# State scan and output stage of a delta-rule layer as one block, with the chunk products between the scan's steps

## The chip, the cores and the metric

The kernel runs on one core of a Trainium2 chip. The metric is the device time of one execution in microseconds (us); below, a time is either the median of several executions or one execution that the hardware profiler recorded.

## The reference, cut to what matters

The program is two transformer layers. The change is in the attention of the first, a gated delta rule over 2 sequences (batches) of 4096 tokens, 16 heads of 16 channels, 256 channels in all:

```python
def step(state, inp):                       # one token
    q_t, k_t, v_t, a_t, b_t = inp
    state = a_t[..., None, None] * state
    stored = jnp.einsum('bhij,bhj->bhi', state, k_t)
    delta = b_t[..., None] * (v_t - stored)
    state = state + jnp.einsum('bhi,bhj->bhij', delta, k_t)
    return state, jnp.einsum('bhij,bhj->bhi', state, q_t)
...
var = jnp.mean(out * out, axis=-1, keepdims=True)
out = (out * jax.lax.rsqrt(var + 1e-06) * rms_w).reshape(b, s, E)
x = x + ga * ((out * silu(h @ Wgate)) @ Wout)
```

The kernel works on chunks of 16 tokens. The state is carried from chunk to chunk, 256 chunks in each batch one after the other; what a chunk's tokens do to each other is a product of small blocks that needs no order. All arithmetic is float32.

## The kernel before, in words

A stage `build_delta_chunks` comes first and leaves in DRAM, for every token, the rows of `vw` (what the scan needs), `qkd` (the blocks of the products inside a chunk) and the gate before its silu (in `rows`). Then come the two stages that the change touches, each a block of its own; between two blocks all engines meet at a barrier and the semaphores are cleared. Within a block each engine has its own program, and they meet by semaphores.

**`build_state_scan`** goes over 32 tiles of 128 tokens (8 chunks) of both batches at once, so it has 256 steps `c`. In a step, for each batch: TensorE reads the state (`read_ps`, L1073, four matmuls of 128 rows by 32 columns); VectorE subtracts (`solved`, L1160); TensorE writes (`write_ps`, L1082, four matmuls of 16 by 64), onto what ScalarE has put there (the state times its decay, L1117); VectorE masks the sum into the new `state` (L1165). Every one of these waits for the one ahead. float32 matmuls run as two instructions each, so the 8 reads of a step are 16 in the trace. Between reads and writes, and between writes and the next reads, four of the eight steps of a tile also turn (transpose) a part of the next tile's `wq_rows` into `turn_ps` (L1058); ScalarE and VectorE copy it out (L1105, L1148) one step later. SyncE (SP) loads the next tiles, 20 DMAs each; GpSimd (POOL) issues 16 DMAs per tile that store `solved` to DRAM as `solved_u` and `solved_q` (L1039).

**`build_delta_outputs`** goes over the same tokens again in 32 pairs `m` of 128-token tiles. It loads `solved_u`, `solved_q` and `qkd` back, makes block pairs of `qkd` (ScalarE, L1356), multiplies them with `u` (`mix`, L1311: 128 matmuls of 32 by 32 with 16 columns, 256 instructions, per pair), adds `solved_q` (L1413), takes squares, sums, root and reciprocal per head, multiplies by that and by the gate's silu (L1364 to L1430), turns the result (L1321), projects it with `w_gated` (L1330), adds `x` (L1438) and stores `x1`. Program order in each engine is written by hand.

Of the kernel before, what the change touches and what calls it, by code (L numbers as in the profile page):

```python
# [937 lines left out]
def build_state_scan(nc, d, gamma_last):  # L938

    N = TILE_CHUNKS  # L940
    with ExitStack() as ctx:
# [13 lines left out]
        turn_ps = [ps(f"turn_ps{i}", [P, HALVES, 2 * P]) for i in both]  # L955
        read_ps = [ps(f"read_ps{b}", [P, 512]) for b in range(BATCH)]
        write_ps = [ps(f"write_ps{b}", [P, HALVES, 512]) for b in range(BATCH)]
        consts, cleared = map(sem, ("consts", "cleared"))
        rows_in = [sem(f"rows_in{i}") for i in both]
        wq_in = [sem(f"wq_in{i}") for i in both]  # L960
        out_done = [sem.from_zero(f"out_done{i}") for i in both]
        turned, wq_low, wq_high, gammas_ready = map(sem, ("turned", "wq_low", "wq_high", "gammas_ready"))
# [6 lines left out]

        vw_v = d["vw"].rearrange("(b i p) f -> b i p f", b=BATCH, p=P)  # L970
        vw_c = d["vw"].rearrange("(b i c t) f -> b i t c f", b=BATCH, c=N, t=CHUNK)
        PAIR = BATCH_TILES // 2
# [5 lines left out]
        TURN_AT, COPY_AT, TAKE_AT = 1, 2, 7  # L978
# [8 lines left out]

        sem.start()
        with nc.Block() as block:
            @block.sync  # L990
            def _(sync):
                sync.dma_start(ident[:, :], d["ident"]).then_inc(consts, 16)
                sync.dma_start(block_mask[:, :], d["block_mask"]).then_inc(consts, 16)
                sync.wait_ge(cleared, at(4))
# [6 lines left out]
                def load(tile, i):  # L1001
                    for b in range(BATCH):
                        for u in range(UNITS):
                            sync.dma_start(k_rows[i][rows_of(u), b, :, :],
                                           vw_c[b, bass.ds(tile, 1), :, :, 2 * DIM + unit_column(u):2 * DIM + unit_column(u) + WIDTH].rearrange("a t c f -> (a t) c f")).then_inc(rows_in[i], 16)
                            sync.dma_start(u_rows[i][rows_of(u), b, :, :],
                                           vw_c[b, bass.ds(tile, 1), :, :, unit_column(u):unit_column(u) + WIDTH].rearrange("a t c f -> (a t) c f")).then_inc(rows_in[i], 16)

                def tile_pair(ii, left):
                    for i in both:  # L1010
                        tile = ii * 2 + i

                        for b in range(BATCH):
                            sync.wait_ge(state_written[b], at((tile + 1) * N))
                        if left > 3 + i:
                            load_wq(tile + 3, 1 - i)
                        if left > 2 + i:
                            load(tile + 2, i)

                for i in both:  # L1020
# [4 lines left out]
                with sync.Fori(0, PAIR - 2) as ii:  # L1025
                    tile_pair(ii, 6)
                tile_pair(PAIR - 2, 4)
                tile_pair(PAIR - 1, 2)

            @block.gpsimd  # L1030
            def _(pool):
                def store(tile, i):
                    for b in range(BATCH):
                        pool.wait_ge(u_ready[b], at((tile + 1) * N))
                        for u in range(UNITS):
                            for a in range(2):
                                lines = slice(u * QUAD + a * CHUNK, u * QUAD + (a + 1) * CHUNK)
                                to = solved_v[a][b, bass.ds(tile, 1), :, :, unit_column(u):unit_column(u) + WIDTH].rearrange("a t c f -> (a t) c f")
                                pool.dma_start(to, solved[i][lines, b, :, :]).then_inc(out_done[i], 16)  # L1039

                with pool.Fori(0, PAIR) as ii:
                    for i in both:
                        store(ii * 2 + i, i)
                for i in both:
                    pool.wait_ge(out_done[i], PAIR * STORES)

            @block.tensor
            def _(pe):
                pe.wait_ge(consts, at(32))

                def turn(tile, i, pair, n, k):
# [3 lines left out]
                    if n >= 2 and k == 0:  # L1055
                        pe.wait_ge(wq_low, at(tile * SETS + n - 1))
                        pe.wait_ge(wq_high, at(tile * SETS + n - 1))
                    mm = pe.transpose(turn_ps[n % 2][:, k, 0:P], wq_rows[i][:, n // 2, n % 2, k * P:(k + 1) * P], ident[:, :])  # L1058
                    if k == HALVES - 1:
                        mm.then_inc(turned, 1)  # L1060

                def tile_pair(ii, more):
                    for i in both:
# [3 lines left out]
                        for c in range(N):  # L1067
                            turning = TURN_AT <= c < TURN_AT + SETS and (more or i == 0)
                            for b in range(BATCH):
                                pe.wait_ge(state_ready[b], at(tile * N + c + 1))  # L1070
                                for u in range(UNITS):
                                    k = u % HALVES
                                    mm = pe.matmul(read_ps[b][u * QUAD:(u + 1) * QUAD, 0:WIDTH], wq[i][:, b, u, c, :], state[b][:, k, :], start=True, stop=True, skip_group_check=True)  # L1073
                                mm.then_inc(state_read[b], 1)
                            if turning:
                                turn(tile + 1, 1 - i, ii + i, c - TURN_AT, 0)
                            for b in range(BATCH):
                                pe.wait_ge(decay_ready[b], at(tile * N + c + 1))
                                pe.wait_ge(u_ready[b], at(tile * N + c + 1))
                                for u in range(UNITS):  # L1080
                                    k = u % HALVES
                                    mm = pe.matmul(write_ps[b][side_of(u), k, 0:WIDTH], k_rows[i][rows_of(u), b, c, :], solved[i][rows_of(u), b, c, :], start=False, stop=True, skip_group_check=True)  # L1082
                                mm.then_inc(state_written[b], 1)
                            if turning:
                                turn(tile + 1, 1 - i, ii + i, c - TURN_AT, 1)
# [10 lines left out]
                with pe.Fori(0, PAIR - 1) as ii:  # L1096
                    tile_pair(ii, more=True)
                tile_pair(PAIR - 1, more=False)

            @block.scalar  # L1100
            def _(act):
                def copy_turned(tile, i, n):
# [3 lines left out]
                             turn_ps[n % 2][side_of(0), :, 0:P].rearrange("p k (c t) -> p k c t", c=N)).then_inc(wq_low, 1)  # L1106

                def tile_pair(ii, more):
                    for i in both:
                        tile = ii * 2 + i  # L1110
                        act.wait_ge(gammas_ready, at((tile + 1) * BATCH))
                        for c in range(N):
# [6 lines left out]
                            if COPY_AT <= c < COPY_AT + SETS and (more or i == 0):  # L1119
                                copy_turned(tile + 1, 1 - i, c - COPY_AT)  # L1120

                act.wait_ge(cleared, at(4))
                for n in range(SETS):
                    copy_turned(0, 0, n)
                act.wait_ge(primed, at(1))
                with act.Fori(0, PAIR - 1) as ii:
                    tile_pair(ii, more=True)
                tile_pair(PAIR - 1, more=False)

            @block.vector  # L1130
            def _(vec):
# [13 lines left out]
                def copy_turned(tile, i, n):  # L1145
# [3 lines left out]
                                    turn_ps[n % 2][side_of(HALVES), :, 0:P].rearrange("p k (c t) -> p k c t", c=N)).then_inc(wq_high, 1)  # L1149

                def tile_pair(ii, more):
                    for i in both:
# [4 lines left out]
                        for c in range(N):  # L1157
                            for b in range(BATCH):
                                vec.wait_ge(state_read[b], at(tile * N + c + 1))
                                vec.tensor_tensor(solved[i][:, b, c, :], u_rows[i][:, b, c, :], read_ps[b][:, 0:WIDTH], ALU.subtract).then_inc(u_ready[b], 1)  # L1160
                            if c == TAKE_AT and (more or i == 0):
                                take_gammas(tile + 1, 1 - i, tile)
                            for b in range(BATCH):
# [3 lines left out]
                            if COPY_AT <= c < COPY_AT + SETS and (more or i == 0):  # L1167
                                copy_turned(tile + 1, 1 - i, c - COPY_AT)
# [5 lines left out]
                with vec.Fori(1, PAIR - 1) as ii:  # L1174
                    tile_pair(ii, more=True)
                tile_pair(PAIR - 1, more=False)

# [6 lines left out]


def build_delta_outputs(nc, d):

    T = CHUNK
    Q = 4
    QUADS = TILES // Q  # L1190
    PAIRS_OF_TILES = TILES // 2
    BATCH_PAIRS = PAIRS_OF_TILES // BATCH
    EIGHTS = TILES // 8
    XS = 4
    with ExitStack() as ctx:
        sb = lambda name, shape: ctx.enter_context(nc.sbuf_tensor("do_" + name, shape, F32))
        ps = lambda name, shape: ctx.enter_context(nc.psum_tensor("do_" + name, shape, F32))
        sem = Semaphores(nc, ctx, "do_")
        both = range(2)
        ident = sb("ident", [P, P])  # L1200
        parity = sb("parity", [P, 2])
        w_out = sb("w_out", [P, HALVES, DIM])
        rms_w = sb("rms_w", [P, 1])
        ga = sb("ga", [P, BATCH, DIM])
        w_gated = sb("w_gated", [P, BATCH, HALVES, DIM])
        u = [sb(f"u{i}", [P, 2, DIM]) for i in both]
        read = [sb(f"read{i}", [P, Q, DIM]) for i in both]
        qkd = [sb(f"qkd{i}", [P, Q, DIM]) for i in both]
        gate = [sb(f"gate{i}", [P, 8, DIM]) for i in both]
        x = [sb(f"x{i}", [P, Q, DIM]) for i in range(XS)]  # L1210
        o = [sb(f"o{i}", [P, 2, DIM]) for i in both]
        squares = sb("squares", [P, 2, DIM])
        rms = sb("rms", [P, 2, 2 * HEADS])
        blocks = [sb(f"blocks{i}", [P, 2, HEADS, 2, T]) for i in both]
        oT = [sb(f"oT{i}", [P, 2, HALVES, P]) for i in both]
        mix_ps = [ps(f"mix_ps{i}", [P, 2, DIM]) for i in both]
        tr_ps = [ps(f"tr_ps{i}", [P, 2, HALVES, P]) for i in both]
# [1985 lines left out]
```

## Time and profile before

| | us |
|---|---|
| median of 3 runs | 3278.88 (3274.41 to 3279.36) |
| the profiled execution | 3282.24 |
| its span in the trace | 3280.6 |
| first `solved` of the scan to its last `state` | 743.44 to 1236.66 |
| first DMA of the output block, first sum in it | 1255.19, 1276.28 |
| last sum into `x`, first DMA of the block behind | 1530.04, 1538.69 |

Of the span TensorE is busy 75% (its weight loads 56%), VectorE 61%, ScalarE 41%, POOL 30%. Times in the trace are us from the span's start. PEclk is the clock granted to TensorE as a share of 2.4 GHz: 1.00 is 2.4 GHz, 0.50 is 1.2 GHz. PE rows are matmuls, PEld rows are the weight loads that go with them; a row with a count stands for so many instructions in a row, and its length is from the start of the first to the end of the last.

### The profile page before, as it was taken

To read this page: it belongs to the slowest core of one execution; us is meant where nothing else is said; L and a number is where in the kernel's file an instruction comes from. 1 tells how busy PE (TensorE), PEld (TensorE's weight loads), DVE (VectorE), ACT (ScalarE), POOL (GpSimd) and SP (SyncE) were. 2 spreads that over 40 slices of the span, in tenths; PEclk is the share of its full clock that TensorE was granted. 3 is DMA by queue.
4 is the path that set the end of the run, shared out by engine and by line. 5 is a ranking of instruction groups with operands and counts; after the bars stand their busy time and mean duration, and the time that the engine had idled before them with its cause. 6 is when DMAs were issued, how large, how long until landed. Compare 5 with 4: busy or idle time off the path is not lost. (4 is left out here: it accounts for less than half of the span.)

```text
span 3280.6 us, 107549 instructions
## 1 busy us (share of the span) xinstructions
PE 2459.2 (75%) x42112; PEld 1828.4 (56%) x42112; DVE 2007.2 (61%) x5362; ACT 1330.2 (41%) x3184; POOL 975.2 (30%) x1247
## 2 busy tenths in 40 slices
PE   7988886348888884664667488888887369999990
PEld 3555554335555553554343265555566269999980
DVE  3387987945666662454821377777776765555547
ACT  4766675225666663442500144444443002222223
POOL 1222232114555551111000222221221026666650
PEclk9999997555555555877867699999998579999995
DMA  3457787774444445655389312222221612222219
GB/s 130 164 196 265 252 323 266 262 260 101 106 102 100 104 88 154 201 184 176 131 335 391 100 68 85 93 93 84 89 93 63 234 37 85 89 83 83 51 34 310
DMA packets 349685, 497.36 MB, mean 152 GB/s; under 512 B 118780, under 2 KB 268559, under 8 KB 344808
## 3 DMA queue, kind: packets, MB, share of 16 engines
q1 hardware_dynamic: 258600, 272.99, 25.6%
q0 software_dynamic: 67584, 177.02, 16.7%
q10 hardware_dynamic: 23360, 45.69, 3.7%
q8 instruction: 61, 1.00, 0.1%
q14 instruction: 80, 0.66, 0.1%
HBM read 311.68 MB, written 190.46 MB: 153 GB/s over the span
## 5 line engine op out<-in xcount | busy, mean ns | idle before, releaser
L1117 ACT ACTIVATE ss_write_ps<-ss_state,ss_gammas 128x64 f32<-128x64 f32 x1024 | 263.3, 303 | 196.2 <-DVE ss_state L1165 196.2
L2884 PE MATMUL se_up_ps<-se_xT,se_w 128*128 128x128 f32 x2176 | 266.4, 276 | 0.0
L435 PE MATMUL dc_rows_ps<-dc_weights,dc_hT 128*128 128x512 f32 x512 | 260.9, 634 | 5.9 <-ACT dc_rows L581 5.6
L2892 PE MATMUL se_y_ps<-se_w,se_aT 128*128 128x256 f32 x1088 | 257.2, 379 | 0.0
L2884 PEld LDWEIGHTS se_up_ps<-se_xT,se_w 128*128 128x128 f32 x2176 | 255.1, 193 | 0.1
L2949 DVE COPY se_w<-mx_weights 128x2048 f32 x136 | 167.2, 1231 | 142.7 <-issue 130.2
L2847 POOL DMA_INDIRECT scratch_picked<-se_y,se_give x136 | 196.9, 1448 | 70.7 <-issue 55.0
L2841 POOL DMA_INDIRECT se_xs<-scratch_h,se_take x136 | 141.3, 1039 | 240.3 <-DVE se_take L2966 229.6
L1165 DVE TENSOR_TENSOR ss_state<-ss_write_ps,ss_block_mask 128x128 f32<-128x128 f32 x512 | 129.2, 291 | 135.2 <-PE ss_write_ps L1082 135.2
L1082 PE MATMUL ss_write_ps<-ss_solved,ss_k_rows 16*64 16x64 f32 x4096 | 180.4, 322 | 38.4 <-DVE ss_solved L1160 38.4
L1039 POOL DMA_DIRECT2D scratch_solved_u<-ss_solved x256 | 135.3, 529 | 246.1 <-DVE ss_solved L1160 179.5
L2892 PEld LDWEIGHTS se_y_ps<-se_w,se_aT 128*128 128x128 f32 x1088 | 196.4, 190 | 21.1
L1082 PEld LDWEIGHTS ss_write_ps<-ss_solved,ss_k_rows 16*64 16x64 f32 x4096 | 136.4, 208 | 94.1 <-ACT ss_write_ps L1117 62.0
L1073 PE MATMUL ss_read_ps<-ss_state,ss_wq 128*32 128x64 f32 x4096 | 167.8, 314 | 26.5 <-DVE ss_state L1165 25.8
L2395 POOL TENSOR_TENSOR wa_exps<-wa_exps,wa_nears 128x192 f32<-128x192 f32 x64 | 40.4, 632 | 453.0 <-ACT wa_one L2330 453.0
L2919 ACT COPY se_xT<-se_xt_ps 128x256 f32<-128x256 f32 x136 | 50.6, 372 | 281.3 <-PE se_xt_ps L2874 281.3
L2924 ACT ACTIVATE se_aT<-se_up_ps 128x512 f32<-128x512 f32 x136 | 81.2, 597 | 196.0 <-PE se_up_ps L2884 196.0
L1073 PEld LDWEIGHTS ss_read_ps<-ss_state,ss_wq 128*32 128x32 f32 x4096 | 105.0, 150 | 80.6 <-DVE ss_state L1165 77.1
L1160 DVE TENSOR_TENSOR ss_solved<-ss_u_rows,ss_read_ps 128x64 f32<-128x64 f32 x512 | 107.3, 220 | 60.3 <-PE ss_read_ps L1073 51.8
L1039 POOL DMA_DIRECT2D scratch_solved_q<-ss_solved x256 | 135.3, 529 | 14.1 <-issue 11.0
L2197 PE MATMUL wa_wide_ps<-wa_hT,wa_w_cols 128*128 128x512 f32 x256 | 137.1, 686 | 0.0
L435 PEld LDWEIGHTS dc_rows_ps<-dc_weights,dc_hT 128*128 128x128 f32 x512 | 92.2, 201 | 80.2 <-issue 66.5
(402 smaller groups left out, 5555.4 us busy)
## 6 DMA issues: line engine op xcount, KB each, us to landing
scratch_rows<-dc_rows POOLq DMA_DIRECT2D x64, 512.0 KB, 6.1
scratch_vw<-dc_out POOLq DMA_DIRECT2D x64, 512.0 KB, 5.9
ex_w<-in_w_all SPq DMA_DIRECT2D x32, 1024.0 KB, 19.9
dc_c_rows<-scratch_rows SPq DMA_DIRECT2D x64, 384.0 KB, 5.6
w_first<-in_w_all SPq DMA_DIRECT2D x24, 1024.0 KB, 19.2
ss_wq_rows<-scratch_vw SPq DMA_DIRECT2D x128, 128.0 KB, 2.3
scratch_picked<-wa_zeros ACTq DMA_DIRECT2D x32, 512.0 KB, 3.2
cb_y<-scratch_picked SPq DMA_DIRECT2D x32, 512.0 KB, 8.4
```

The lines of the kernel that those rows point to most:

```text
L435: mm = pe.matmul(to, hT[i][:, k, :], weights[:, k, columns], start=(k == 0), stop=(k == HALVES - 1), skip_group_check=True)
L1039: pool.dma_start(to, solved[i][lines, b, :, :]).then_inc(out_done[i], 16)
L1073: mm = pe.matmul(read_ps[b][u * QUAD:(u + 1) * QUAD, 0:WIDTH], wq[i][:, b, u, c, :], state[b][:, k, :], start=True, stop=True, skip_group_ ...
L1082: mm = pe.matmul(write_ps[b][side_of(u), k, 0:WIDTH], k_rows[i][rows_of(u), b, c, :], solved[i][rows_of(u), b, c, :], start=False, stop=Tr ...
L1117: ins = act.activation(write_ps[b][:, k, 0:WIDTH], state[b][:, k, :], ACT.Copy, scale=gammas[i][:, b, k, c:c + 1])
L1165: vec.tensor_tensor(state[b][:, :, :], write_ps[b][:, :, 0:WIDTH], block_mask[:, :].unsqueeze(1).broadcast_to([P, HALVES, WIDTH]), ALU.mul ...
L2197: mm = pe.matmul(bank[:, :], w_cols[:, which, k, m * P:(m + 1) * P], moving[:, k, 0:STEP], start=(k == 0), stop=(k == HALVES - 1))
L2841: pool.indirect_dma_start(xs[i % (2 * AHEAD)][:, :], None, d["h3"], bass.IndirectOffsetOnAxis(ap=take[i % (2 * AHEAD)][:, :], axis=0), bou ...
L2847: pool.indirect_dma_start(d["picked"], bass.IndirectOffsetOnAxis(ap=give[i][:, :], axis=0), y[i][:, :], None, bounds_check=PICKS * TOKENS ...
L2884: mm = pe.matmul(up_ps[i % 2][:, c * P:(c + 1) * P], w[i % (2 * AHEAD)][:, k * DFF + c * P:k * DFF + (c + 1) * P], xT[i % 2][:, k, :], sta ...
L2892: mm = pe.matmul(y_ps[i % 2][:, 0:DIM], aT[i % 2][:, c, :], w[i % (2 * AHEAD)][:, HALVES * DFF + c * DIM:HALVES * DFF + (c + 1) * DIM], st ...
L2949: vec.tensor_copy(w[i % (2 * AHEAD)][:, :], weights[:, bass.ds(expert, 1), :].rearrange("p a f -> p (a f)")).then_inc(w_ready, 1)
```

## The change

Both blocks become one, `build_scan_and_outputs`. The scan's steps stay what they are. `mix` of tile m (both batches) is cut into 14 pieces that stand in the two gaps of steps 0 to 6 of tile m+2: slot 0 is between reads and writes, slot 1 between writes and the next reads. A piece of `count` is `count` heads with 4 matmuls, 8 instructions, each. The turns stay in four pairs per tile, one in slot 1 of step c and one in slot 0 of step c+1, and are copied out in that step, between VectorE's subtraction and its mask; there is one `turn_ps` in place of two. The sums are in step 7, squares and norm in steps 0 to 3 of the tile behind it, on ScalarE and VectorE; the multiplications by norm and gate go to POOL, behind its stores. The gated rows of all 32 tiles stay on chip in `gate`, which is loaded (8 DMAs of 1 MB) and put through silu during tiles 0 and 1. The turns of the gated rows, the projection and the sum with `x` come behind the scan, tile by tile, with the last two tiles' `mix` and last three norms among them. `solved_u` and `solved_q` still go through DRAM.

```diff
+    MIX_LAST = (1, 6)
+    NORM_LAST = (1, 6, 10)
+    MIX_PIECES = {(0, 0): 3, (0, 1): 2, (1, 0): 1, (1, 1): 2, (2, 0): 1, (2, 1): 2, (3, 0): 1, (3, 1): 2, (4, 0): 1, (4, 1): 4, (5, 0): 3, (5, 1): 4, (6, 0): 3, (6, 1): 3}
...
             def _(sync):
+                def store_x(m):
+                    sync.wait_ge(x_ready, at(m + 1))
+                    sync.dma_start(unit_tiles(d["x1"], m), x[m % XS][:, :, :]).then_inc(x_out[m % XS], 16)
+                def load_x(m):
+                    if m >= XS:
+                        sync.wait_ge(x_out[m % XS], at(m // XS * 16))
+                    sync.dma_start(x[m % XS][:, :, :], unit_tiles(d["x"], m)).then_inc(x_in[m % XS], 16)
...
                 for i in both:
                     load_wq(i, i)
                     load(i, i)
+                load_gate(0)
+                load_qkd(0, 0)
                 sync.wait_ge(turned, at(SETS))
                 load_wq(2, 0)
+                for j in range(1, 4):
+                    load_gate(j)
...
             def _(pool):
+                        if has_unit(tile, 2):
+                            multiply(tile - 2, i)
...
             def _(pe):
                         for c in range(N):
...
+                            if turning and 1 <= c <= SETS:
+                                turn(tile + 1, 1 - i, ii + i, c - 1, 1)
+                            outputs_part(tile, i, ii, c, 0)
...
+                            if turning and c < SETS:
+                                turn(tile + 1, 1 - i, ii + i, c, 0)
+                            outputs_part(tile, i, ii, c, 1)
...
+                for m in range(BATCH_TILES):
+                    if m in MIX_LAST:
+                        mix(BATCH_TILES - 2 + MIX_LAST.index(m), MIX_LAST.index(m), PAIR, 0, BATCH * HEADS)
+                    if m + 1 < BATCH_TILES:
+                        turn_o(m + 1)
+                    project(m)
...
             def _(act):
+                def silu(e):
+                    if e % 4 == 0:
+                        act.wait_ge(gate_in[e // 4], at(16 * BATCH))
+                    act.activation(gate[:, 2 * e:2 * e + 2, :, :], gate[:, 2 * e:2 * e + 2, :, :], ACT.Silu).then_inc(silued, 1)
+                def outputs_part(tile, i, ii, c):
+                    if c == 0 and has_unit(tile, 3):
+                        square(tile - 3, 1 - i)
+                    if c == 3 and has_unit(tile, 3):
+                        root(tile - 3)
+                    if c in (5, 6) and has_unit(tile, 1):
+                        make_block(tile - 1, 1 - i, ii + i, c - 5)
+                    if isinstance(tile, int) and tile < 2:
+                        silu(tile * N + c)
...
             def _(vec):
+                def outputs_part(tile, i, ii, c, slot):
+                    if (c, slot) in ((1, 1), (2, 1)) and has_unit(tile, 3):
+                        reduce(tile - 3, c - 1)
+                        if c == 2:
+                            variances(tile - 3)
+                    if (c, slot) == (3, 1) and has_unit(tile, 3):
+                        invert(tile - 3)
+                    if c == 7 and has_unit(tile, 2):
+                        add(tile - 2, i, ii, slot)
```

How this stands on TensorE, in its program order. First the scan before, two turning steps of one tile: `ss_read_ps` are the reads, `ss_write_ps` the writes, `ss_turn_ps` the turns (x8 are the 8 matmuls of a group).

```order
L1073 MATMUL ss_read_ps<-ss_state,ss_wq 32x64 x8
L1058 MATMUL ss_turn_ps<-ss_ident,ss_wq_rows 128x128
L1082 MATMUL ss_write_ps<-ss_solved,ss_k_rows 64x64 x8
L1058 MATMUL ss_turn_ps<-ss_ident,ss_wq_rows 128x128
L1073 MATMUL ss_read_ps<-ss_state,ss_wq 32x64 x8
```

And now step 3 and the start of step 4 of a tile in the changed kernel, where `ss_row_ps` are the pieces of `mix` (x4 is one head's four matmuls).

```order
L1253 MATMUL ss_read_ps<-ss_state,ss_wq 32x64 x8
L1197 MATMUL ss_turn_ps<-ss_ident,ss_wq_rows 128x128
L1212 MATMUL ss_row_ps<-ss_u,ss_blocks 32x16 x4
L1263 MATMUL ss_write_ps<-ss_solved,ss_k_rows 64x64 x8
L1197 MATMUL ss_turn_ps<-ss_ident,ss_wq_rows 128x128
L1212 MATMUL ss_row_ps<-ss_u,ss_blocks 32x16 x8
L1253 MATMUL ss_read_ps<-ss_state,ss_wq 32x64 x8
L1197 MATMUL ss_turn_ps<-ss_ident,ss_wq_rows 128x128
L1212 MATMUL ss_row_ps<-ss_u,ss_blocks 32x16 x4
L1263 MATMUL ss_write_ps<-ss_solved,ss_k_rows 64x64 x8
L1212 MATMUL ss_row_ps<-ss_u,ss_blocks 32x16 x16
```

The pieces stand ahead of the next group of the scan in both gaps, so that group's weights are loaded behind them. Then the start of ScalarE's program in the scan, steps 0 and 1 of tile 0 in the changed kernel (`ss_gate` is the silu, `ss_write_ps` the decay).

```order
L1356 ACTIVATE ss_write_ps<-ss_state,ss_gammas 128x64 x4
L1334 ACT_TABLE_LOAD
L1334 ACTIVATE ss_gate<-ss_gate 128x1024
L1356 ACTIVATE ss_write_ps<-ss_state,ss_gammas 128x64 x4
L1299 COPY ss_wq<-ss_turn_ps 64x16x16
```

The silu of step 0 stands ahead of the decay of step 1.

## Rows read from the trace of the kernel before

**Rows 1.** Stretches: length, busy time of PE, PEld, DVE, ACT, POOL, PEclk, DMA, GB/s

```profile
743.40:1236.70 493.30, 431.86 (x8424) 286.06 (x8424) 298.47 (x1210) 299.85 (x1144) 262.74 (x498) 0.50 0.43 99
1255.20:1276.30 21.10, 4.13 (x278) 3.94 (x278) 0.02 (x1) 5.75 (x6) 4.76 (x6) 0.50 0.96 312
1306.00:1531.00 225.00, 152.06 (x7526) 130.78 (x7525) 109.39 (x199) 96.23 (x155) 26.29 (x34) 0.80 0.56 178
```

**Rows 2.** Timeline from the scan's first load to the block behind the outputs

```profile
732.45 0.33 SPq L998 DMA_DIRECT2D ss_wq_rows<-scratch_vw  x1
...
741.34 0.64 SPq L1006 DMA_DIRECT2D ss_u_rows<-scratch_vw  x1
...
743.44 0.35 DVE L1160 TENSOR_TENSOR ss_solved<-ss_u_rows,ss_read_ps 128x64 f32<-128x64 f32 x2 [4.59 <-DMA ss_u_rows<-scratch_vw]
...
1236.14 0.53 POOL L1039 DMA_DIRECT2D scratch_solved_u<-ss_solved  x1 [5.00 <-DVE ss_solved L1160]
1236.15 0.51 DVE L1165 TENSOR_TENSOR ss_state<-ss_write_ps,ss_block_mask 128x128 f32<-128x128 f32 x2 [0.48 <-PE ss_write_ps L1082]
...
1244.85 0.53 POOL L1039 DMA_DIRECT2D scratch_solved_q<-ss_solved  x1
...
1529.35 0.69 DVE L1438 TENSOR_TENSOR do_x<-do_x,do_y_ps 128x512 f32<-128x512 f32 x1 [1.04 <-PE do_y_ps L1330]
...
1538.69 0.34 SPq L1527 DMA_DIRECT2D tc_x<-scratch_x  x1
```

**Rows 3.** Timeline of the scan, weight loads: a plain step, then a turning one

```profile
990.48 0.42 PEld L1073 LDWEIGHTS ss_read_ps<-ss_state,ss_wq 128*32 128x32 f32 x16 [0.42 <-DVE ss_state L1165]
991.38 0.55 PEld L1082 LDWEIGHTS ss_write_ps<-ss_solved,ss_k_rows 16*64 16x64 f32 x16 [0.47 <-ACT ss_write_ps L1117]
992.30 0.41 PEld L1073 LDWEIGHTS ss_read_ps<-ss_state,ss_wq 128*32 128x32 f32 x16 [0.38 <-DVE ss_state L1165]
992.89 0.18 PEld L1058 LDWEIGHTS ss_turn_ps<-ss_ident,ss_wq_rows 128*128 128x128 f32 x1 [0.17 <-issue]
993.29 0.52 PEld L1082 LDWEIGHTS ss_write_ps<-ss_solved,ss_k_rows 16*64 16x64 f32 x16 [0.22 <-issue]
993.93 0.18 PEld L1058 LDWEIGHTS ss_turn_ps<-ss_ident,ss_wq_rows 128*128 128x128 f32 x1
994.33 0.42 PEld L1073 LDWEIGHTS ss_read_ps<-ss_state,ss_wq 128*32 128x32 f32 x16 [0.22 <-DVE ss_state L1165]
```

**Rows 4.** Timeline of the same turning step: ScalarE, VectorE and the reads' matmuls

```profile
992.28 1.03 ACT L1117 ACTIVATE ss_write_ps<-ss_state,ss_gammas 128x64 f32<-128x64 f32 x4 [0.84 <-DVE ss_state L1165]
992.30 0.66 PE L1073 MATMUL ss_read_ps<-ss_state,ss_wq 128*32 128x64 f32 x16 [0.19 <-DVE ss_state L1165]
...
993.85 0.50 DVE L1165 TENSOR_TENSOR ss_state<-ss_write_ps,ss_block_mask 128x128 f32<-128x128 f32 x2 [0.61 <-PE ss_write_ps L1082]
```

**Rows 5.** Timeline of the output block, weight loads of `mix` and of the turn behind

```profile
1277.83 1.80 PEld L1311 LDWEIGHTS do_mix_ps<-do_u,do_blocks 32*32 32x32 f32 x128 [4.87 <-issue]
...
1291.55 1.61 PEld L1311 LDWEIGHTS do_mix_ps<-do_u,do_blocks 32*32 32x32 f32 x113 [2.76 <-issue]
...
1293.20 0.71 PEld L1321 LDWEIGHTS do_tr_ps<-do_ident,do_o 128*128 128x128 f32 x4
```

**Rows 6.** The same block later: a pair's projection, a pair's turns, two pairs' projections

```profile
1400.58 3.11 PEld L1330 LDWEIGHTS do_y_ps<-do_w_gated,do_oT 128*128 128x128 f32 x8
...
1406.77 0.42 PEld L1321 LDWEIGHTS do_tr_ps<-do_ident,do_o 128*128 128x128 f32 x4
...
1525.58 3.32 PEld L1330 LDWEIGHTS do_y_ps<-do_w_gated,do_oT 128*128 128x128 f32 x16
```

**Rows 7.** Groups by line: busy us, mean ns of one, idle before them

```profile
L1372 ACT ACTIVATE do_gate<-do_gate 128x2048 f32<-128x2048 f32 x8 | 15.3, 1909 | 56.0 <-DMA do_gate<-scratch_rows 56.0
L1372 ACT ACT_TABLE_LOAD x8 | 10.3, 1283 | 0.1
...
L2382 POOL TENSOR_TENSOR wa_pT<-wa_qT,wa_pT 128x1024 f32<-128x1024 f32 x16 | 37.6, 2347 | 42.2 <-ACT wa_pT L2323 42.2
```

More of the change, by code:

```diff
@@ L977, in build_state_scan @@
         SETS = BATCH * 2
-        TURN_AT, COPY_AT, TAKE_AT = 1, 2, 7
+        TAKE_AT = 5
         def rows_of(u):
@@ L1030, in _ @@
+                sync.wait_ge(out_done[1], PAIR * STORES - STORES // 2)
+                load_solved(BATCH_TILES - 1, 1)
+                for m in range(BATCH_TILES):
+                    store_x(m)
+                    if m + XS - 2 < BATCH_TILES:
+                        load_x(m + XS - 2)
+                for i in range(XS):
+                    sync.wait_ge(x_out[i], at((BATCH_TILES - i + XS - 1) // XS * 16))
             @block.gpsimd
             def _(pool):
[L1032 to L1039, printed above, removed]
@@ L1054, in turn @@
                         pe.wait_ge(wq_in[i], at((pair + 1) * WQ_LOADS))
[L1055 to L1058, printed above, removed]
+                    if n >= 1 and k == 0:
+                        pe.wait_ge(wq_low, at(tile * SETS + n))
+                        pe.wait_ge(wq_high, at(tile * SETS + n))
@@ L1059, in turn, with mix @@
+                    mm = pe.transpose(turn_ps[:, k, 0:P], wq_rows[i][:, n // 2, n % 2, k * P:(k + 1) * P], ident[:, :])
                     if k == HALVES - 1:
                         mm.then_inc(turned, 1)
+                def mix(m, i, ii, first, end):
+                    if first == 0:
+                        pe.wait_ge(u_in[i], at(ii * 16))
+                        pe.wait_ge(blocks_ready, at(m + 1))
+                        pe.wait_ge(summed, at(m))
+                        pe.sem_inc(begun, 1)
+                    for nh in range(first, end):
+                        n, h = divmod(nh, HEADS)
+                        for j in range(4):
+                            tokens = slice(32 * j, 32 * j + 32)
+                            mm = pe.matmul(row_ps[tokens, n, h * HEAD:(h + 1) * HEAD], blocks[i][tokens, n, h, :, :].rearrange("p c t -> p (c t)"),
+                                           u[i][tokens, n, h * HEAD:(h + 1) * HEAD], start=True, stop=True, skip_group_check=True)
+                    if end == BATCH * HEADS:
+                        mm.then_inc(mixed, 1)
@@ L1062, in tile_pair @@
+                def outputs_part(tile, i, ii, c, slot):
+                    if (c, slot) in MIX_SLOTS and has_unit(tile, 2):
+                        mix(tile - 2, i, ii, *MIX_SLOTS[c, slot])
                 def tile_pair(ii, more):
@@ L1173, in _ @@
                 tile_pair(0, more=True)
-                with vec.Fori(1, PAIR - 1) as ii:
+                gate_weights()
+                tile_pair(1, more=True)
+                with vec.Fori(2, PAIR - 1) as ii:
                     tile_pair(ii, more=True)
                 tile_pair(PAIR - 1, more=False)
+                for m in range(BATCH_TILES):
+                    if m in NORM_LAST:
+                        n = NORM_LAST.index(m)
+                        reduce(BATCH_TILES - 3 + n, 0)
+                        reduce(BATCH_TILES - 3 + n, 1)
+                        variances(BATCH_TILES - 3 + n)
+                        invert(BATCH_TILES - 3 + n)
+                        if n < BATCH:
+                            for half in range(BATCH):
+                                add(BATCH_TILES - 2 + n, n, PAIR, half)
+                    add_x(m)
 BATCH_TILES = SEQ // P
```

501 lines of the change are left out of this document (232 added, 269 removed).

## The prediction

> **What bounds the kernel now.** I read the stretches first, then the timeline where the two blocks begin and end, then the timeline inside single steps. The scan lasts 493.2 us from its first `solved` to the end of its last `state` (743.44 to 1236.66), 15.4 us a tile; from there to the first DMA of the block behind it are 302.0 us more (to 1538.69), which hold the last stores, the barrier and the whole output block [rows 2]. In the scan TensorE shows 88% busy (431.86 of 493.30 us) at a granted clock of 0.50, and no other engine over 61% [rows 1]. But a busy engine isn't the bound here: a step is a ring of waits. In the plain step the reads' weights start at 990.48, the writes' at 991.38 and the next reads' at 992.30, each row ended by VectorE or ScalarE [rows 3]. So reads to writes takes 0.90 us, writes to reads 0.92, together 1.82. In the turning step the same way takes 0.99 and 1.04, together 2.03, and now the turn stands ahead: its weights start 0.59 us after the reads' and 0.64 after the writes', and the next group's 0.40 behind that [rows 3]. These three numbers, 0.59, 0.64 and 0.40, price everything that is put into a gap.
>
> **What is removed.** The 302.0 us behind the scan. Nothing of it is on the path of the scan, so all of it is to be had, less what comes in its place.
>
> **What comes behind the scan now.** 32 tiles of turn and projection, one after the other on TensorE. A pair's four turns take 0.42 us of weight loads, two projections 3.32 (1.66 each), both at the high clock [rows 6]: 2.1 us a tile, 67 us. At the low clock a projection alone takes 3.11 [rows 6] and the turns 0.71 [rows 5]. I take the high one: between 1306 and 1531 the granted clock averaged 0.80 in a block that stalled often [rows 1], and here TensorE has its next tile ready. Copies, sums and DMAs of a tile lie under it: VectorE's sum takes 0.69 us [rows 2], and 512 KB in and out per 2.1 us are 250 GB/s, under the 312 that the queues moved when full [rows 1]. Add two `mix` in one piece (2 x 1.80 for each, at the low clock 7 us together [rows 5], less at the high one: 5), some 4 us until the clock rises, 4 for the last sum and three norms that hold VectorE: 80 us. From the last sum to the next block 8.65 us (1530.04 to 1538.69 [rows 2]) stay. Sum 88.7, so 213 us are saved behind the scan.
>
> **What comes ahead of the steps.** SP issues 40 DMAs for tiles 0 and 1 at 0.468 us (19 steps from 732.45 to 741.34 [rows 2]), then the first gate load, at 752. These are 2.1 MB; at 312 GB/s [rows 1] 6.7 us, landing at 759. ScalarE waits for them in step 0 of tile 0, ahead of the decay of step 1, which would otherwise start near 745 (the first `solved` at 743.44 and most of a step's second half). So step 1 is some 15 us late; its table load (1.28 us [rows 7]) lies in that wait. The other 15 silus take about 1 us each (1.91 for twice as much [rows 7]) beside 1.03 us of decay [rows 4] and a copy; that fills the step and adds some 0.2 each, 3 us. One more table load and four products for the weights: 3. Together 21 us.
>
> **What the pieces cost in a gap.** The burst of 128 `mix` instructions took 0.19 us more than that of 113, so 0.013 each, and after the burst of 113 the next weights started 1.65 us after its first (1291.55 to 1293.20): 112 x 0.013 and 0.19 for the change of shape [rows 5]. A piece of 1, 2, 3 or 4 heads (8, 16, 24, 32 instructions) so holds TensorE 0.28, 0.385, 0.49, 0.59 us. With a start at 0.59 or 0.64 as the turn has it:
> - reads to writes: 3 heads 1.08; turn and 1 head 0.59 + 0.40 + 0.28 = 1.27;
> - writes to reads: turn and 2 heads 0.64 + 0.40 + 0.385 = 1.425; 4 heads 1.23; 3 heads 1.13.
>
> Step 0 is 1.08 + 1.425 = 2.51, steps 1 to 3 2.70 each, step 4 1.27 + 1.23 = 2.50, step 5 2.31, step 6 2.21, step 7 1.82: 19.4 us a tile, 4.0 more than 15.4. That is the upper bound, with each change of shape paid in full. The lower bound pays 0.013 per instruction alone, and only where it goes past the gap of today: reads to writes 0.90 (3 heads) and 1.09 (with turn), writes to reads 1.25, 1.06 and 0.95; steps 2.15, 3 x 2.34, 2.15, 1.96, 1.85, 1.82, which makes 16.95 a tile, 1.5 more. The turn of today pays in full, and is the nearest row; the pieces are smaller tiles than a turn. I take 18.8, three quarters of the way to the upper bound: 3.4 us x 30 tiles (tiles 0 and 1 have no `mix`) = 101 us; bounds 45 and 121.
>
> In the turning step the reads' matmuls end at 992.96 (992.30 and 0.66) and the turn's weights start at 992.89 [rows 3, 4]: nothing was loaded under them. The Trainium skill, on the page "TensorE: Matmul & The Clock Gate", Part 3, under "The mechanism", says that a weight load overlaps matmuls in flight only when its row group differs. Reads use all 128 rows and a piece's four matmuls use all four row groups, so by that rule nothing overlaps, and the sum would be that of the upper bound, 3210 us; with full overlap it would be that of the lower one, 3135. By that rule the dearer end is the likelier, and the trace agrees at the turn.
>
> **What is covered.** VectorE waits 0.61 us ahead of its mask [rows 4]; the copy of a turn stands there now, and reduce, norm and sums stand where TensorE is the later one. ScalarE's decay is 1.03 us with 0.84 idle ahead of it [rows 4]; squares, roots and block pairs, one instruction in a step and some 0.5 us by the 1.91 for 2048 elements [rows 7], fit in a step of 2.2 and more. POOL's 16 stores take 9.2 us a tile (1236.14 to 1245.38 [rows 2]); its two products of 512 elements are about 1.2 us each by the 2.35 for 1024 [rows 7]: 11.6 of 18.8 us. Without that cover a late store would delay SP's load of `u`; the stores are issued by 9.2 us after their tile, and `mix` wants `u` 18.8 us after it. SP has 23 DMAs per tile in place of 20.
>
> **Sum.** The profiled execution is 3282.2 us: less 213, plus 21, plus 101, is 3191. The median of the runs shown is 3.4 us below that execution, so 3188.
>
> **Rivals.**
> - *The pieces hide* (16.95 a tile): 3282 - 213 + 21 + 45 - 3 = 3131 us, and up to 3155 between. Against it speaks the turn of [rows 3], which never hid behind the writes.
> - *The clock rises in the scan.* Filled gaps leave TensorE little idle. If it is granted 1.00 there, reads, writes, turns and pieces all shrink, and a tile would be no longer than today's 15.4: 3087 us. Against it: 88% busy was not enough in [rows 1]. The Trainium skill, same page, under "What's actually happening", says that activity releases the throttle; the trace has not shown it for this scan.
> - *The tail stays at the low clock*: 3.11 + 0.71 [rows 5, 6] in place of 2.1, about 4.3 a tile with what lies between, 70 us more: 3258.
> - *Slower than before: short pieces run at the pace of the reads.* 16 reads load in 0.41 us [rows 3], 0.026 each, twice the 0.013 of a long burst. 256 instructions a tile would then cost 3.3 us more than the upper bound, 22.7 a tile, 219 us in all: 3306. It decides at 21.8 a tile, 0.022 us per instruction. For it speaks only that no row shows a short burst of these; against it, that a read has four times the rows and four times the columns of a piece's matmul.
> - *No change*: the wait for the gate or a late `u` (a tile short by 7 us) eating just the gain. Nothing points there.
>
> **Chances.** Forecast band (3155 to 3225) 0.58; pieces hide 0.17; clock rises 0.06; slow tail or a further stall (3225 to 3272) 0.11; about the same 0.02; slower 0.06. To leave out no more than 0.2, the range goes from 3105, under the hiding case, to 3240, over the upper bound of the pieces; the likeliest case alone is 3155 to 3225. A measurement of this kernel can tell 0.2% (6.5 us) from no change. Faster by more 0.92, within 0.02, slower 0.06.
>
> **What would show it.** Right: a scan at PEclk 0.50 with tiles near 18.8 us; reads' weights starting straight behind a piece, not behind VectorE; ScalarE idle some 15 us in step 0 of tile 0 for the gate's DMA; a tail of about 80 us at PEclk near 1.00 with TensorE without gaps. Wrong: rows of the reads still released by `state` with a tile under 17.5 (pieces hide), PEclk above 0.6 in the scan, a tail over 100 us, or TensorE waiting for `u` or for blocks at step 0. The forecast falls most easily by the price of a change of shape, paid 14 times a tile in 30 tiles: 0.1 us more or less there is 42 us.

## The result: slower, and the profile after

The changed kernel takes 3298.8 us (median of 4, 3295.0 to 3300.2), the kernel before 3279.1 (4 runs, 3274.4 to 3281.4): a ratio of 1.006, 95% interval 1.0043 to 1.0077. Forecast was 3188. The profiled execution has a span of 3298.6 us. Ratios here and below compare executions in the usual, fast state; one of nine of the four-tile kernel below, 4095.3 us at a granted clock of 0.539, is left out of its ratio.

Stretches of the profile after, the scan and what comes behind it (columns as in [rows 1]):

```profile
760.00:1460.00 700.00, 595.27 (x16066) 434.47 (x16070) 354.81 (x1380) 381.39 (x1279) 329.85 (x555) 0.50 0.45 117
1460.00:1560.00 100.00, 82.22 (x912) 70.92 (x904) 28.00 (x52) 21.79 (x40) 14.15 (x20) 0.89 0.60 179
```

Timeline of after: the last state, the last sum of x, the first DMA of the block behind (these answer to [rows 2]):

```profile
1460.24 0.50 DVE L1475 TENSOR_TENSOR ss_state<-ss_write_ps,ss_block_mask 128x128 f32<-128x128 f32 x2 [0.15 <-PE ss_write_ps L1263]
...
1549.68 0.69 DVE L1445 TENSOR_TENSOR ss_x<-ss_x,ss_write_ps 128x512 f32<-128x512 f32 x1 [1.04 <-PE ss_write_ps L1234]
...
1556.05 0.36 SPq L1584 DMA_DIRECT2D tc_x<-scratch_x  x1
```

Behind the scan 95.3 us are left of 302.0 (1460.74 to 1556.05), at a granted clock of 0.89: that part came nearly as forecast. The scan went from 493.2 us to 718.9 (its first `solved` starts at 741.83), where 615 were forecast (493 + 21 + 101): 104 us too many, more than the 91 us that the change was to gain. Its clock stayed at 0.50. By the starts of the reads, tiles 2 to 4, ahead of the first return of TensorE's loop, take 19.5 to 21.4 us, tiles 5 to 28 take 21.4 to 24.5. (The loop holds tiles 4 to 29, two in a round; a return is the jump from the end of its body to its start.) Most of the extra stands at one place of the loop, once per round. Timeline of after, weight loads about one return (the idle time in brackets, and what ended it; "issue" is nothing that the profile shows):

```profile
1098.68 0.41 PEld L1212 LDWEIGHTS ss_row_ps<-ss_u,ss_blocks 32*32 32x32 f32 x24 [0.17 <-issue]
1099.13 0.52 PEld L1263 LDWEIGHTS ss_write_ps<-ss_solved,ss_k_rows 16*64 16x64 f32 x16
1099.76 0.41 PEld L1212 LDWEIGHTS ss_row_ps<-ss_u,ss_blocks 32*32 32x32 f32 x24
1100.21 0.19 PEld L1253 LDWEIGHTS ss_read_ps<-ss_state,ss_wq 128*32 128x32 f32 x7
1101.19 0.34 PEld L1253 LDWEIGHTS ss_read_ps<-ss_state,ss_wq 128*32 128x32 f32 x9 [0.79 <-issue]
1101.93 0.55 PEld L1263 LDWEIGHTS ss_write_ps<-ss_solved,ss_k_rows 16*64 16x64 f32 x16 [0.40 <-issue]
1106.13 0.42 PEld L1253 LDWEIGHTS ss_read_ps<-ss_state,ss_wq 128*32 128x32 f32 x16 [3.66 <-issue]
1106.73 0.19 PEld L1212 LDWEIGHTS ss_row_ps<-ss_u,ss_blocks 32*32 32x32 f32 x6 [0.17 <-issue]
1109.70 0.39 PEld L1212 LDWEIGHTS ss_row_ps<-ss_u,ss_blocks 32*32 32x32 f32 x18 [2.79 <-issue]
```

In step 6 a piece, the writes, a piece and the next reads follow each other without a gap, as the forecast had it; the reads then stop once, after 7 of 16. Step 7's writes end, TensorE's loads stand 3.66 us, then come 16 reads, the first piece starts, and after 6 of its 24 loads stands 2.79 us more. No semaphore is waited for inside a piece, so by the program no other engine's result and no transfer of data can have made the second gap. The trace also holds a record of the loop's branch (the instruction that jumps back): the one at 1102.31 is 3.44 us long. Over the loop the twelve branches taken are 3.4 to 3.9 us long, 43.2 in sum with the last, untaken one (0.08); the second gap, 2.4 to 2.9 each time from the start of one load to that of the next, makes 32.5 more: 75.7 us. In the kernel before a taken branch is 0.21 to 0.23 us.

In the list of waits of the whole span two rows of the scan are released by nothing but "issue" (us in total, times, longest; the first also counts the 0.17 to 0.22 us ahead of each piece where the shape of the loads changes):

```profile
PEld ss_row_ps L1212 <- issue: 115.6, 355, 2.8
...
PEld ss_read_ps L1253 <- issue: 62.9, 38, 4.1
```

One queue carries something new in these stretches: packets of 16 KB, labelled as instructions. The scan of before (745 to 1236 us; packets, MB, share):

```profile
q8 instruction: 8, 0.13, 0.1%
```

and of after (760 to 1460 us):

```profile
q8 instruction: 148, 2.42, 1.5%
```

A round of the loop holds 2154 of TensorE's instructions in the trace (1040 weight loads, as many matmuls, 74 others), in the kernel before 1120; the pieces of two tiles are 1024 of the difference. That made the theory, tested below: **the body no longer fits where TensorE keeps its code, and at every return it is fetched anew.** The rivals: late waits at the change of tiles (turned rows, loads, stores), the new loads, and pieces that cost more than their rows say.

### The profile page after: what moved, and what is told of

It is laid out like the page before. It is cut to its first block and busy times, and to the rows that moved or that the text cites. A ratio compares the mean times of both kernels' runs of the same rounds, so it can differ in the third digit from the quotient of the medians.

```text
span 3298.6 us, 107740 instructions
## 1 busy us (share of the span) xinstructions
PE 2533.4 (77%) x42112; PEld 1898.5 (58%) x42112; DVE 1968.2 (60%) x5362; ACT 1319.3 (40%) x3178; POOL 1015.8 (31%) x1263
## 5 line engine op out<-in xcount | busy, mean ns | idle before, releaser
L1212 PE MATMUL ss_row_ps<-ss_u,ss_blocks 32*32 32x16 f32 x8192 | 198.3, 212 | 43.3 <-issue 41.6
L1212 PEld LDWEIGHTS ss_row_ps<-ss_u,ss_blocks 32*32 32x32 f32 x8192 | 150.6, 142 | 126.7 <-issue 115.6
L2904 POOL DMA_INDIRECT scratch_picked<-se_y,se_give x136 | 198.5, 1460 | 69.3 <-issue 54.0
L1253 PE MATMUL ss_read_ps<-ss_state,ss_wq 128*32 128x64 f32 x4096 | 176.0, 314 | 56.8 <-issue 54.1
L1263 PE MATMUL ss_write_ps<-ss_solved,ss_k_rows 16*64 16x64 f32 x4096 | 187.3, 324 | 24.6 <-ACT ss_write_ps L1356 15.4
```

Of the source, the lines that this page charges most:

```text
L1212: mm = pe.matmul(row_ps[tokens, n, h * HEAD:(h + 1) * HEAD], blocks[i][tokens, n, h, :, :].rearrange("p c t -> p (c t)"), u[i][tokens, n, ...
L1253: mm = pe.matmul(read_ps[b][u_ * QUAD:(u_ + 1) * QUAD, 0:WIDTH], wq[i][:, b, u_, c, :], state[b][:, k, :], start=True, stop=True, skip_gro ...
L1263: mm = pe.matmul(write_ps[b][side_of(u_), k, 0:WIDTH], k_rows[i][rows_of(u_), b, c, :], solved[i][rows_of(u_), b, c, :], start=False, stop ...
L2904: pool.indirect_dma_start(d["picked"], bass.IndirectOffsetOnAxis(ap=give[i][:, :], axis=0), y[i][:, :], None, bounds_check=PICKS * TOKENS ...
```

## Experiments: the loop's code

All ratios below are to the kernel before, run on the same chip.

**The loop written out.**

```diff
-                with pe.Fori(2, PAIR - 1) as ii:
+                for ii in range(2, PAIR - 1):
                     tile_pair(ii, more=True)
```

> The changed kernel with TensorE's scan loop written out (13 times two tiles in a row instead of a loop of 13 rounds); instructions, order and waits stay. Theory (TensorE fetches its code anew at each return of a loop whose body of some 2150 instructions it cannot hold; 13 rounds x 7.5 us = 98 us): 3299 - 98 = 3201 us (3190 to 3215), tiles 4 to 29 at 18.7 to 19.5 us, no issue gap of several us inside a group of matmuls. Rival A (the waits at the change of tiles, for turned rows, loads or stores, are late): nothing changes, 3299 us. Rival B (the pieces cost more than their rows say, or the new loads slow the scan): 3299 us as well, tiles still 22 to 24 us.

3219.4 us, ratio 0.9826 (0.9803 to 0.9849): faster than before, with the same work, order and waits. 79 us are gone, close to the 75.7 counted above; the 98 expected were too many, for 13 returns at 7.5 us, where twelve are taken at 6.3. The stretch of the scan (it begins and ends 9 us later than the scan):

```profile
748.00:1386.00 638.00, 594.46 (x16339) 437.75 (x16340) 358.24 (x1388) 385.60 (x1287) 335.87 (x564) 0.50 0.52 134
```

TensorE is busy 594 us as in after (595), while the scan itself, 739.15 to 1376.77, lasts 637.6 us, 81 less than in after. A tile that is not held up takes 18.91 us; the mean of tiles 2 to 30 is 19.60. The rest, 0.69 a tile and 20 us in all, is the same fault in small, gaps in the middle of a group of loads:

```profile
1198.19 0.39 PEld L1212 LDWEIGHTS ss_row_ps<-ss_u,ss_blocks 32*32 32x32 f32 x19 [0.17 <-issue]
1200.08 0.19 PEld L1212 LDWEIGHTS ss_row_ps<-ss_u,ss_blocks 32*32 32x32 f32 x5 [1.50 <-issue]
```

The trace holds 20 such gaps of over 0.3 us from tile 3 of the scan to the first products behind it. Counted in TensorE's order, each weight load with its matmul, all 20 stand multiples of 256 instructions apart, to within one. That is a pattern of the code's place and not of what the code does.

**Four tiles in the loop's body,** in the changed kernel and, without anything of the change, in the kernel before (the cut is from the latter; in the changed kernel the loop starts at 1, which makes 6 rounds and 5 returns):

```diff
-                with pe.Fori(0, PAIR - 1) as ii:
-                    tile_pair(ii, more=True)
+                with pe.Fori(0, PAIR // 2 - 1) as twos:
+                    tile_pair(twos * 2, more=True)
+                    tile_pair(twos * 2 + 1, more=True)
+                tile_pair(PAIR - 2, more=True)
```

> The changed kernel with four tiles in TensorE's loop body instead of two: 6 rounds from tile 4 to tile 27, tiles 28 and 29 written out behind it. Theory (a price at each return, not for each tile): 6 returns instead of 13, 98 x 6/13 = 45 us of stall left, 3299 - 53 = 3246 us (3235 to 3262), with the long steps only at every fourth tile. Rivals (waits at the change of tiles; pieces or loads): 3299 us, long steps at every second tile as before.

> The kernel before, with nothing of the change in it, but four tiles in TensorE's scan loop instead of two (about 2240 instructions instead of 1120; 7 rounds, tiles 28 to 31 behind it). Theory (a body beyond what TensorE holds is fetched anew at each return): 7 x 6 to 7.5 us = 42 to 52 us more, 3279 + 45 = 3324 us (3310 to 3335), the long steps at every fourth tile and instruction packets all through the scan. Rivals (the stall belongs to the change's own waits, pieces or loads): 3279 us, no difference.

The changed kernel so takes 3261.9 us (0.9956, 0.9942 to 0.997), between the two-tile loop and none and at the upper end of what was expected, and takes over 22 us only about the change from each fourth tile to the next. The kernel before becomes slower, 3301.6 (1.0073, 1.0052 to 1.0094). This is the run that decides: no piece, no new load and no new wait is in it. One return of its loop:

```profile
802.23 0.54 PEld L1082 LDWEIGHTS ss_write_ps<-ss_solved,ss_k_rows 16*64 16x64 f32 x16 [0.43 <-ACT ss_write_ps L1119]
806.48 0.42 PEld L1073 LDWEIGHTS ss_read_ps<-ss_state,ss_wq 128*32 128x32 f32 x16 [3.70 <-issue]
```

Six branches taken of 3.3 to 3.7 us make 21.0; 25 were measured. The 42 to 52 expected were too many: they counted seven returns, and here the second gap is missing.

**The kernel before, written out.**

> The kernel before with TensorE's scan loop written out, nothing else. Theory (its body of 1120 instructions fits, so the loop costs nothing to begin with; code in a straight line arrives in time): 3277 us, within 5 us of the kernel before, tiles at 15.4 us. Rival (writing the loop out spares a branch or register price of its own, which would be part of the 79 us gained in the changed kernel): 5 us a round less, 15 x 5 = 75 us, 3202 us.

3275.1 us, 0.9985 (0.9972 to 0.9997): at most 0.3% faster, tiles at 15.5 us. Writing out has no gain of its own worth 79 us.

**A shorter body.** In the loop's tiles only the last heads' products are made, so the output lacks the others: the last 1, then the last 16, of 32 (the line that changes; `some` is that number, in the loop's tiles alone).

```diff
-                    for nh in range(first, end):
+                    for nh in range(max(first, BATCH * HEADS - some) if some else first, end):
```

> The changed kernel, loop kept, but in the loop (tiles 4 to 29) the chunk products of 31 of the 32 heads of a tile are left out, so that its output is not the reference's; waits, signals, copies and loads stay. The body falls from about 2150 to about 1660 instructions. Theory: it fits, the stall of 98 us goes, and with it 26 x 3.0 us = 78 us that the pieces take by the steps' own rows: 3299 - 176 = 3123 us (3105 to 3150), no instruction packets in the middle of the scan. Rival A (waits at the change of tiles, or the new loads): only the pieces' 78 us go, 3221 us, and the steps at the change of a pair stay at 5 us or more.

> The changed kernel, loop kept, with 16 of the 32 heads' chunk products left out in the loop's tiles (output not the reference's): the body holds about 1900 instructions instead of 2150. Theory (what counts is whether the body still fits, not how many pieces there are; the run with one head took 15.3 us a tile and had no stall): the stall goes altogether and with it half of the pieces' 3.6 us a tile: 3299 - 98 - 26 x 1.8 = 3154 us (3140 to 3175), tiles near 17.1 us. Rival (the stall grows with the number of pieces, each a little late): half of both stays, 3299 - 49 - 47 = 3203 us, the steps at the change of a pair still 1 to 2 us longer.

Both expectations miscounted the body, as they took off two instructions for a matmul where it is four; it holds 1162 and 1642. With 1162: 3116.7 us (0.9504), branches of 0.21 us, tiles of 15.3 to 16.5 us. A return there is released by VectorE, as in the kernel before:

```profile
922.81 0.55 PEld L1264 LDWEIGHTS ss_write_ps<-ss_solved,ss_k_rows 16*64 16x64 f32 x16 [0.43 <-ACT ss_write_ps L1357]
923.81 0.42 PEld L1254 LDWEIGHTS ss_read_ps<-ss_state,ss_wq 128*32 128x32 f32 x16 [0.45 <-DVE ss_state L1476]
```

With 1642: 3177.3 us (0.9681, 0.9651 to 0.971), between the two expectations. Its branches alternate, 0.22 us and then 3.5 to 4.4: it is held up at every second return. So the number of instructions alone draws no sharp line between a body that fits and one that doesn't.

**One pair more ahead of the loop,** which moves the loop's start by 2154 instructions and takes one round away:

```diff
+                tile_pair(2, more=True)
-                with pe.Fori(2, PAIR - 1) as ii:
+                with pe.Fori(3, PAIR - 1) as ii:
```

> The changed kernel with one pair of tiles more written out ahead of TensorE's loop, which so has 12 rounds instead of 13 and stands 2154 instructions further on in the code. After each return the changed kernel stands still twice: in the branch (3.4 to 3.9 us) and again 51 instructions later (2.4 to 2.9 us), in the middle of the first piece. Theory (the second stall is the next 16 KB block of code, 256 instructions of 64 bytes, so that the loop's start lies 51 before the end of a block): the start moves by 2154 - 8 x 256 = 106 within the block, the next block comes only after about 200 instructions, some 3.6 us later, time enough to be fetched; the branch's stall stays, the second one goes: 3299 - 6.3 for the round less - 11 x 2.1 = 3269 us (3262 to 3276). Rival (the second stall belongs to the first piece, which waits for its rows or its blocks): it stays where it is, 3299 - 6 = 3293 us.

3267.7 us (0.9962, 0.9949 to 0.9975), where 3269 was expected. A return now has one long gap, the branch's, and the piece behind it runs through:

```profile
1087.91 0.55 PEld L1263 LDWEIGHTS ss_write_ps<-ss_solved,ss_k_rows 16*64 16x64 f32 x16 [0.43 <-issue]
1092.02 0.42 PEld L1253 LDWEIGHTS ss_read_ps<-ss_state,ss_wq 128*32 128x32 f32 x16 [3.56 <-issue]
1092.61 0.41 PEld L1212 LDWEIGHTS ss_row_ps<-ss_u,ss_blocks 32*32 32x32 f32 x24 [0.17 <-issue]
```

So the second gap was the next block of code, and blocks of 256 instructions (packets of 16 KB, so 64 bytes for each) foretold that it goes. The place agrees: in the changed kernel the second gap comes 51 instructions behind each of the twelve taken branches, and there lies one of the multiples of 256 at which the written-out kernel has its gaps. The counts bear out the same size: between 800 and 1200 us of the span the instruction queue moved no packet in the kernel before, 55 in that kernel written out, where 400 us at 560 instructions per 15.5 us make 56 blocks, 84 in the changed one written out (86 by the same sum), 87 in the changed one. With the body of 1162 it moved 5 from 900 to 1260 us. Packets alone cost little: the 55 came with tiles of 15.5 us, 15.4 without. What costs, by these runs, is a return to code that has to be fetched again, and a stretch of code that runs faster than it arrives.

The Trainium skill, on the page "Runtime: NRT & Kernel Launch", under "Instruction fetch mechanics", says that TensorE's instruction memory holds 2048 instructions and is refilled in blocks of 256. It also says that a taken branch whose target isn't in the current window of two blocks has to wait until a DMA has brought the target's block. The stop at the branch and the size of a block are as the traces have them. A window of two blocks is not: bodies of 1120 and 1162 instructions return in 0.21 to 0.23 us. With 2048 the traces agree for the bodies of 1120, 1162 and 2154, while 1642 still stops at every second return. Counted from the loop's start, 51 ahead of a block's end, those 1642 instructions touch eight blocks, just 2048 instructions; that a block fetched ahead then pushes out the first would fit, but no run tests it. The page also calls the crossing from block to block mostly hidden: so it was at 15.5 us a tile in the kernel before written out, but 0.69 us a tile show in the changed one.

## Experiments: the gate and the size of a piece

**The silus one tile later,** with TensorE's loop kept and then written out; and, written out, two of the gate's four pairs of loads behind those that SP issues during tiles 0 and 1 (that edit is not shown):

```diff
-                    if isinstance(tile, int) and tile < 2:
-                        silu(tile * N + c)
+                    if isinstance(tile, int) and 1 <= tile < 3:
+                        silu((tile - 1) * N + c)
```

> The changed kernel, loop kept, with ScalarE's sixteen silus one tile later (beside tiles 1 and 2 instead of 0 and 1). Theory (ScalarE's 16.4 us wait for the gate in tile 0 holds every decay behind it, and the time falls away since the gate has landed by tile 1): 3299 - 15 = 3284 us (3278 to 3291), tile 0 at 17 to 18 us. Rival (tile 0 waits for something else that the loads hold up, or the silus in tile 2 cost there what they spare): 3299 us.

> Both mends in one kernel: TensorE's scan loop written out and the silus one tile later; everything else as in the changed kernel. If the two costs are independent: 3219 - 15 = 3204 us (3197 to 3212), faster than both kernels. If a silu in tile 2 costs its 1.9 us on the path eight times: 3219 us.

> TensorE's loop written out and the silus one tile later (together 3219 us, the first piece waiting 11.4 us for its rows in place of the silus), and now two of the four loads of the gate moved behind the loads of tiles 0 and 1. Theory (the gate's loads hold the DMA engines, and whatever is queued behind them comes late, first the silus, then the first piece's rows): 3219 - 10 = 3209 us (3202 to 3214), tile 2 at 21 us instead of 31. Rival (the bytes are too many for the first three tiles in whatever order): the wait moves to the silus of tile 2 again, 3219 us.

3297.3, 3218.8 and 3214.5 us: the first two give nothing, the third a few us at most, where 10 were expected (0.9807, 0.9781 to 0.9832, against 0.9803 to 0.9849 without it). The wait of 16.4 us moved. In after, waits between 740 and 800 us (us in total, times, longest):

```profile
ACT ss_gate L1334 <- DMA ss_gate<-scratch_rows: 16.4, 1, 16.4
```

with the silus later and the loop kept, tile 0 takes 20.6 us instead of 33.5 and tile 2 31.3 instead of 21.4:

```profile
PE ss_row_ps L1212 <- DMA ss_u<-scratch_solved_u: 11.4, 1, 11.4
```

and with the loads spread (and the loop written out) both come back, smaller, and tile 2 takes 26.9 us:

```profile
PE ss_row_ps L1215 <- DMA ss_u<-scratch_solved_u: 7.5, 1, 7.5
...
ACT ss_gate L1337 <- DMA ss_gate<-scratch_rows: 6.0, 1, 6.0
```

8.4 MB of gate have to come in beside the scan's own loads, and in each of these three orders something that is wanted early came late. My theory that the time would fall away was wrong.

**Six pieces of 5 or 6 heads** in gaps without a turn, instead of fourteen; then all mends in one.

```diff
-    MIX_PIECES = {(0, 0): 3, (0, 1): 2, (1, 0): 1, (1, 1): 2, (2, 0): 1, ...
+    MIX_PIECES = {(0, 0): 5, (4, 1): 6, (5, 0): 5, (5, 1): 6, (6, 0): 5, (6, 1): 5}
```

> The changed kernel with TensorE's loop written out, and a tile's 32 chunk products cut into 6 pieces of 5 or 6 heads in the gaps that hold no turn, instead of 14 pieces of 1 to 4 heads. Theory (a head costs little, a piece costs by the slot it stands in: by the steps' rows with and without pieces, 1 to 2 heads beside a turn cost 0.24 to 0.32 us, 3 heads in a gap without one 0.15 to 0.19 us, and each further head 0.06 to 0.1 us): 6 x 0.35 = 2.1 us a tile instead of 3.6, tiles near 17.4 us, 3219 - 30 x 1.4 = 3177 us (3165 to 3192). Rival (the price goes by the number of heads, 3.6 us for 32): 18.9 us a tile, 3219 us.

> All three mends: loop written out, six pieces, silus later with the gate's loads spread. If they add up: 3219 - 42 - 10 = 3167 us (3150 to 3185), faster than both kernels. If neither pieces nor loads give anything: 3219 us.

3224.2 and 3217.9 us: no gain, where 3177 and 3167 were expected. A tile that isn't held up takes 18.1 to 18.4 us, where 15.4 is a tile without pieces, so most of the price goes by the heads and not by the pieces; and longer bursts are held up more, at the same multiples of 256 instructions, which brings the mean of tiles 2 to 30 back to 19.7. The best run with the reference's output is the one with the loop written out and the loads spread, 3214.5; from the loop alone written out, 3219.4, it can't be told apart.

## Why the prediction was wrong

- **Behind the scan: nearly right.** 95.3 us in place of 88.7 (89.6 and 5.7 for 80 and 8.65). The clock rose, to 0.89.
- **Ahead of the steps: near, a little too dear.** ScalarE waited 16.4 us for the gate where about 15 were forecast; in all, tiles 0 and 1 took 15.9 us longer than before, where 21 were summed. That the wait could be moved away was a later mistake.
- **The pieces in a gap: nearly right in price, wrong in sum; this is the step that failed.** The term is "3.4 us x 30 tiles = 101". From the first reads of tile 2 to the last state the scan took 207 us more than before (791.38 to 1460.74, against 774.35 to 1236.66), twice that. Of these, 79 to 81 are the loop's returns, which go when the loop is written out, and some 20 the code that is held up between; the rest is about what was summed. The term took the pieces' own time for all that 1024 more instructions in a round cost. Nothing in [rows 1 to 7] shows such a gap, as the old body fitted; the order of instructions did show how much longer the body gets.
- **The price itself.** I took 18.8 us a tile, near the upper bound of 19.4, since a change of shape is paid. A tile that isn't held up takes 18.91, its steps 2.51, three of 2.61, 2.41, 2.22, 2.11 and 1.84 (with the loop written out): the working's own pattern, with up to 0.1 us less in a step, as behind a piece less is paid than summed (0.45 us for 24 loads, 1098.68 to 1099.13, for 0.49). Ahead of a turn, too, the load began 0.07 us before the reads' matmuls ended (992.89 and 992.96 [rows 3, 4]), where the working read no overlap. That three quarters of the way to the upper bound came so close is in part luck, as the share was a choice.
- **"What is covered"** priced VectorE, ScalarE, POOL and SP, and not the transfer of TensorE's own code.
- **The rivals.** Pieces hide: no, reads start straight behind a piece (1100.21), not when the state comes. The clock rises in the scan: no, 0.50. Slow tail: no, 0.89 behind the scan. The slower case had nearly the right time, 3306, by a mechanism that didn't occur: it wanted 22.7 us in every tile, and with the loop written out they take 18.9 to 21. Written out so, the kernel takes 3219.4 us, 31 more than the forecast.
- Against the forecast's 3188 (3191 for its profiled execution), the profiled execution of after, 3300.2, is 109 us more: 104 in the scan and 6.6 behind it, less 1.6 by which the first `solved` came sooner.

## What to carry to other kernels

When work is moved into a hardware loop, count the instructions of its body on each engine: a body that outgrows what the engine keeps pays at its returns, here 3.3 to 6.5 us each on TensorE, not at 1162 instructions, at every second return at 1642, at every one at 2154. The sign in a profile is a gap put down to "issue" in the middle of a group with no semaphore, and packets on the instruction queue in a loop's steady state; writing the loop out is the first test. And the wait for a large load did not go away here by letting another consumer stand first: count the bytes up to the point where the last one is wanted.

## What the hardware showed unexpectedly

- A taken branch of TensorE's loop took 0.21 to 0.23 us with bodies of 1120 and 1162 instructions, 3.3 to 4.1 with 2154 and more; with 1642 it took 0.22 and 3.5 to 4.4 in turn.
- The price of a return hangs on where the loop's start lies in its block of 256 instructions: 51 ahead of the block's end cost a second gap of 2.4 to 2.9 us, which moving the start by 106 took away (3299 to 3268 us, with one round less).
- Code in a straight line isn't free either: at 560 instructions in a tile of 15.5 us nothing was lost, at 1077 in one of 18.9 us 0.69 us were lost on average, in gaps that stand multiples of 256 instructions apart.
